# The loop over eight heads, written out on every engine with constant waits and fixed addresses

## The diff under test

Each engine's loop over the heads becomes a loop of Python, so that all eight heads stand in the program one after another. Every wait has a constant, every address is fixed, and the increments of `settle` inside the heads are dropped. Order and operands of the arithmetic stay as they were.

```diff
--- before.py
+++ after.py
@@ -361,16 +361,14 @@
 
                 sp.wait_ge(s.dv_ready if on_vector(c) else s.dp_ready, nth(h, c))
                 at = h * NK + 2 * c
-                src = s1d.rearrange("a p n -> (a p) n")[at:at + 2] if isinstance(h, int) else \
-                    s1d.rearrange("a p n -> (a p) n")[bass.ds(at, 2)]
+                src = s1d.rearrange("a p n -> (a p) n")[at:at + 2]
                 sp.dma_start(sp_sb[:, c % NS], src[:, 0:WIDE].unsqueeze(0).broadcast_to([NK, 2, WIDE])
                              ).then_inc(sp_in[c % NS], 16)
 
             def next_table(h, g):
 
                 sp.wait_ge(s.w_used, NW + (h - 1) * 2 * CH + (g + 1) * GRP)
-                src = table[h * NTG + g].rearrange("(j i) c k -> i j (c k)", j=2) if isinstance(h, int) else \
-                    table[bass.ds(h * NTG + g, 1)].rearrange("o (j i) c k -> (o i) j (c k)", j=2)
+                src = table[h * NTG + g].rearrange("(j i) c k -> i j (c k)", j=2)
                 sp.dma_start(tab_sb[:, g].rearrange("p c k -> p (c k)"), src).then_inc(tab_in[g], 16)
 
             def head_in(h, first, last):
@@ -382,10 +380,8 @@
                     if c % GRP == 0 and c >= CH and not last:
                         next_table(h + 1, g - NTG // 2)
 
-            head_in(0, True, False)
-            with sp.Fori(1, H - 1) as h:
-                head_in(h, False, False)
-            head_in(H - 1, False, True)
+            for h in range(H):
+                head_in(h, h == 0, h == H - 1)
 
             sp.wait_ge(s.w_used, NW + H * 2 * CH)
             sp.dma_start(moew, moe_w).then_inc(s.in_moe_w, 16)
@@ -510,12 +506,11 @@
             def add(h, c):
                 pool.wait_ge(sp_in[c % NS], 16 * (h * (2 * CH // NS) + c // NS + 1))
                 pool.wait_ge(s.w_ready, 2 * (h * 2 * CH + c) + 2)
-                settle(pool)
-                tt(d_sb[:, c % ND].unsqueeze(1), sp_sb[:, c % NS].unsqueeze(1), s0t[:, bass.ds(h, 1), :],
+                tt(d_sb[:, c % ND].unsqueeze(1), sp_sb[:, c % NS].unsqueeze(1), s0t[:, h:h + 1, :],
                    ALU.add).then_inc(s.dp_ready, 1)
 
             pool.wait_ge(s.tr0_read, NTILE + 2)
-            with pool.Fori(0, H) as h:
+            for h in range(H):
                 for c in range(2 * CH):
                     if not on_vector(c):
                         add(h, c)
@@ -662,7 +657,7 @@
             def head_weights(h):
 
                 act.wait_ge(s.vw_done, 2 * h + 1)
-                nc.scalar.copy(wst[:].unsqueeze(1), wqo_sb[:, bass.ds(h, 1), :]).then_inc(s.wst_ready, 1)
+                nc.scalar.copy(wst[:].unsqueeze(1), wqo_sb[:, h:h + 1, :]).then_inc(s.wst_ready, 1)
 
             def queries_out(h, a, q=6):
                 act.wait_ge(s.q_done, 2 * h + a + 1)
@@ -705,7 +700,7 @@
             def first_in_psum(h):
 
                 act.wait_ge(s.dv_ready, NS // VEC_EVERY + h * VCH)
-                nc.scalar.copy(s0_ps, s0t[:, bass.ds(h, 1), :].rearrange("p o (a n) -> p (o a) n", a=2)).then_inc(s.s0_there, 1)
+                nc.scalar.copy(s0_ps, s0t[:, h:h + 1, :].rearrange("p o (a n) -> p (o a) n", a=2)).then_inc(s.s0_there, 1)
 
             def exps(h, before):
                 for c in range(2 * CH):
@@ -722,7 +717,7 @@
             act.wait_ge(s.in_wqo, 16)
             act.wait_ge(s.trz_read, NTILE + 2)
             exps(0, None)
-            with act.Fori(0, H - 1) as i:
+            for i in range(H - 1):
                 exps(i + 1, i)
             head_weights(H - 1)
             for step in (queries_out, prob_exps, values_out, probs_out):
@@ -983,7 +978,7 @@
 
                 dve.wait_ge(s.vw_done, 2 * h + 1)
                 dve.wait_ge(s.acc0_done, h + 1)
-                zh = zbc[:, bass.ds(h, 1), :]
+                zh = zbc[:, h:h + 1, :]
                 half = NB // 2 * (T - 1)
                 nc.vector.tensor_tensor(kvh[:, 0:2, 1:T], ps[:, 4, 0:half].rearrange("p (b t) -> p b t", b=2),
                                         zh[:, :, 0:half].rearrange("p o (b t) -> p (o b) t", b=2), ALU.mult).then_inc(s.acc_read, 1)
@@ -1048,7 +1043,7 @@
 
             dve.wait_ge(s.rq_zero, 1)
             head(0, None)
-            with dve.Fori(0, H - 1) as i:
+            for i in range(H - 1):
                 head(i + 1, i)
             normed_kv(H - 1)
             for step in (mask_scores, prob_sums, to_residual):
@@ -1250,7 +1245,6 @@
             def queries(h, a, q=6):
                 if a == 0:
                     pe.wait_ge(s.wst_ready, h + 1)
-                    settle(pe)
                 lo, hi = HALF_T[a]
                 mm(ps[0:D, q, 0:2 * T], wst[0:D], x2t[:, lo:hi], start=True, stop=True).then_inc(s.q_done, 1)
 
@@ -1328,7 +1321,7 @@
             pe.sem_inc(s.res_att, 1)
             pe.sem_inc(s.vw_done, 1)
             pe_head(0, None)
-            with pe.Fori(0, H - 1) as i:
+            for i in range(H - 1):
                 pe_head(i + 1, i)
             for step in (queries, key_scores, values, turn_probs, output):
                 for a in range(2):
```

## The computation

```python
def _L0_ffn_ref(x, Wq_pk, pk_keys, Wq, keys_table, values_table, Wo):
    DIM, HEADS, NUM_KEYS, PK_TOPK, FINAL_TOPK, P = 64, 8, 64, 16, 16, 2
    NUM_KV = NUM_KEYS ** 2

    def _pk(x, Wq_pk, pk_keys):
        b, n, _ = x.shape
        q = (x @ Wq_pk).reshape(b, n, P, HEADS, DIM // 2).transpose(2, 0, 1, 3, 4)
        sim = jnp.einsum('pbnhd,pkhd->pbnhk', q, pk_keys)
        scores, idx = jax.lax.top_k(sim, PK_TOPK)
        index = (idx[0][..., :, None] + (idx[1] * NUM_KEYS)[..., None, :]).reshape(b, n, HEADS, -1)
        score = (scores[0][..., :, None] + scores[1][..., None, :]).reshape(b, n, HEADS, -1)
        final_scores, pk_idx = jax.lax.top_k(score, FINAL_TOPK)
        final_indices = jnp.take_along_axis(index, pk_idx, axis=-1)
        return jax.nn.softmax(final_scores, axis=-1), final_indices
    b, n, d = x.shape
    q = (x @ Wq).reshape(b, n, HEADS, DIM) * DIM ** (-0.5)
    kv_scores, indices = _pk(x, Wq_pk, pk_keys)
    ind = indices + (jnp.arange(HEADS) * NUM_KV)[None, None, :, None]
    k = jnp.einsum('bnhk,bnhkd->bnhd', kv_scores, keys_table[ind])
    v = jnp.einsum('bnhk,bnhkd->bnhd', kv_scores, values_table[ind])
    sim = jnp.einsum('bihd,bjhd->bhij', q, k)
    sim = jnp.where(jnp.tril(jnp.ones((n, n), dtype=bool)), sim, -jnp.finfo(sim.dtype).max)
    out = jnp.einsum('bhij,bjhd->bhid', jax.nn.softmax(sim, axis=-1), v)
    return out.transpose(0, 2, 1, 3).reshape(b, n, HEADS * DIM) @ Wo
```

## The kernel as it stood

| | before |
|---|---|
| median of three runs | 665.71 us (665.52 to 667.21) |
| the profiled execution | 667.13 us, span 665.3 us |
| PE busy | 565.3 us (85%) |
| DVE busy | 482.2 us (72%) |
| POOL busy | 417.1 us (63%) |
| ACT busy | 393.7 us (59%) |
| DMA queues, hardware_dynamic | 122.08 MB, 56.7% of 16 engines |

### Profiler output for the unedited kernel

How to read it: one execution, slowest core, us unless ns; L and a number is a source line. 1 busy time by engine, 2 the same in 40 slices (tenths; PEclk the granted TensorE clock), 3 DMA queues, 4 the chain that set the end, 5 groups by cost and what they waited for, 6 DMA issues and landing times.

```text
span 665.3 us, 10829 instructions
## 1 busy us (share of the span) xinstructions
PE 565.3 (85%) x2046; PEld 320.9 (48%) x2046; DVE 482.2 (72%) x1514; ACT 393.7 (59%) x862; POOL 417.1 (63%) x345
## 2 busy tenths in 40 slices
PE   3347567654999999999999999999999999879496
PEld 1021245443544555556556556555555555545232
DVE  2445999994777888888888888888978987653511
ACT  2312223233778778879788788788787787531131
POOL 3760021114999989898898898898898898200000
PEclk9997566566899999999999999999999999959578
DMA  6000000008899999998898998888998983200000
GB/s 202 0 0 0 0 1 1 0 1 305 267 309 315 315 306 274 282 296 273 299 293 275 297 285 272 312 279 284 298 281 278 299 242 118 79 0 1 0 0 12
DMA packets 48101, 122.30 MB, mean 184 GB/s; under 512 B 5456, under 2 KB 6128, under 8 KB 47952
## 3 DMA queue, kind: packets, MB, share of 16 engines
q1 hardware_dynamic: 48080, 122.08, 56.7%
HBM read 120.28 MB, written 1.77 MB: 183 GB/s over the span
## 4 chain that ended last, share of the span: by engine, by line
PE 68%; DVE 16%; issue 4%; DMA 4%; ACT 4%; POOL 3%; SPq 0%; DVEq 0%; POOLq 0%; ACTq 0%
PE ps L1241 45%; POOL rings L514 3%; DMA sp_sb<-s1d 3%; DVE kv L885 2%; PE ps L1351 2%; DVE zbc L321 2%; PE ps L1255 2%; DVE rings L876 2%; DVE rings L891 2%; PE ps L1268 1%; PE ps L1265 1%; PE ps L283 1%; PE ps L1400 1%; PE ps L289 1%; PE ps L1276 1%
## 5 line engine op out<-in xcount | busy, mean ns | idle before, releaser
L514 POOL TENSOR_TENSOR rings<-sp_sb,s0t 128x770 f32<-128x770 f32 x224 | 371.1, 1692 | 36.3 <-DVE rings L979 32.6
L1241 PE MATMUL ps<-rings,tab_sb 128*128 128x384 f32 (+1 forms) x1024 | 354.2, 496 | 3.9 <-DVE rings L979 3.9
L715 ACT ACTIVATE ps<-rings,eps_sb 128x384 f32<-128x384 f32 (+1 forms) x512 | 279.1, 577 | 76.6 <-DVE rings L979 51.7
L979 DVE SCALAR_TENSOR_TENSOR rings<-rings,ps 128x384 f32<-128x384 f32 (+1 forms) x512 | 267.7, 553 | 68.7 <-ACT ps L715 55.5
L1241 PEld LDWEIGHTS ps<-rings,tab_sb 128*128 128x128 f32 x1024 | 186.5, 191 | 142.6 <-DVE rings L979 42.2
L502 POOL TENSOR_TENSOR rings<-rings,cut 128x1024 f32<-128x1024 f32 (+1 forms) x7 | 11.8, 1681 | 84.0 <-DVE ez L944 84.0
L1198 PE MATMUL ps<-const_sb,rings 128*128 128x128 f32 (+1 forms) x49 | 12.1, 423 | 23.1 <-POOL rings L502 23.1
L321 DVE RECIPROCAL zbc<-zbc 64x386 f32<-64x386 f32 (+4 forms) x9 | 20.6, 2286 | 15.4 <-ACT zbc L309 15.3
L972 DVE TENSOR_TENSOR rings<-sp_sb,ps 128x770 f32<-128x770 f32 x32 | 30.4, 950 | 0.0
L1161 PE MATMUL ps<-m_sb,xst 64*128 64x512 f32 x24 | 22.6, 1096 | 3.0 <-issue 3.0
L1198 PEld LDWEIGHTS ps<-const_sb,rings 128*128 128x128 f32 (+1 forms) x49 | 9.6, 222 | 30.0 <-POOL rings L502 29.8
(11 more groups left out here) (262 smaller groups left out, 620.1 us busy)
## 6 DMA issues: line engine op xcount, KB each, us to landing
sp_sb<-s1d SPq DMA_DIRECT2D x256, 385.0 KB, 4.5
tab_sb<-in_table SPq DMA_DIRECT2D x64, 256.0 KB, 4.8
s1d<-kv SPq DMA_DIRECT2D x1, 1540.0 KB, 5.9
s0t<-in_moe_w SPq DMA_DIRECT2D x1, 1280.0 KB, 5.4
zbc<-in_pkw SPq DMA_DIRECT2D x1, 256.0 KB, 3.0
wqo_sb<-in_wqo SPq DMA_DIRECT2D x1, 256.0 KB, 3.2
const_sb<-in_const SPq DMA_DIRECT2D x1, 224.5 KB, 2.8
out<-rest SPq DMA_DIRECT2D x2, 96.5 KB, 2.2
```

What stands on the lines that cost most here:

```text
L514: tt(d_sb[:, c % ND].unsqueeze(1), sp_sb[:, c % NS].unsqueeze(1), s0t[:, bass.ds(h, 1), :], ALU.add).then_inc(s.dp_ready, 1)
L715: nc.scalar.activation(ps[:, a, 0:hi - lo], d_sb[:, c % ND, lo:hi], ACT.Exp, bias=eps_sb[:, 2:3]).then_inc(s.e_ready, 1)
L979: nc.vector.scalar_tensor_tensor(w_sb[:, c % NW, lo:hi], d_sb[:, c % ND, lo:hi], 0.0, ps[:, a, 0:hi - lo], ALU.is_ge, ALU.mult).then_inc(s ...
L1241: last = mm(ps[:, 4 + a, 0:hi - lo], tab_sb[:, c // GRP, c % GRP], w_sb[:, c % NW, lo:hi], start=(c == 0), stop=(c == 2 * CH - 1))
```

## On the chip

Run time went up by 1.0%.

The changed kernel takes 672.64 us (median of four runs, 671.8 to 673.2) where the kernel before, beside it, took 665.62 us (665.07 to 667.21). The ratio is 1.0101, with a 95% interval from 1.0080 to 1.0121: slower by 1.0%. The prediction was 665.0 us, no change.

The account below looks back on a forecast made before the run. The prediction took TensorE to bound the seven looped heads (0 to 0.3 us gain) and GpSimd to pace head 0 (0.5 to 1.4 us); about 0.7 us off 665.7 us gave 665.0 us, range 662.5 to 669.0 us.

Parts of the forecast that it names:

- TensorE bounds the loop, and this change has nothing to gain on it: Seven looped heads, 213 to 572 us: TensorE's matmuls busy 358.74 of 359.00 us, so at most 0.26 us to give back.
- On the other engines the change costs nothing: Seven looped heads: faster GpSimd, ScalarE or VectorE would only wait for TensorE's buffers; these heads worth 0 to 0.3 us.
- Head 0 gives 0.5 to 1.4 us back on GpSimd: Head 0, paced by GpSimd's adds: dropping registers between 28 adds may give 0.02 to 0.05 us each.
- The strongest way to be slower: Seven written-out heads fetched as new code, two late fetches of about 1 us each, ending at 679 us; slower 0.23.

## Review

### Why the prediction was wrong

The main cause lies in the handshake of ScalarE (exponential into a PSUM bank) and VectorE (mask product out of it). Each of the two has two waits in front of one instruction of each chunk, one of them for something freed long ago. In the records of the kernel before, the wait that ends last sits on the instruction itself (all 223 products and 222 exponentials of the first block in the seven rounds); in those of the changed kernel it sits, for the same 223 and 222, on a standalone wait ahead of the instruction. That put 0.070 us on VectorE's side and 0.060 us on ScalarE's in the turn shown, so one turn, from one chunk's product to the next one's, went from 1.207 to 1.335 us, past the 1.294 us that TensorE needs for a chunk. TensorE then ran dry behind ScalarE's exponentials for the attention, which interrupt the turns twice a round; it lost 0.42 us a half round on average (0.37 to 0.73), 5.9 us over the seven rounds. With nothing but these two waits written in the other order, the change took 666.43 us beside 666.01 us for the kernel before (ratio 0.9998, interval 0.9978 to 1.0018); with only ScalarE and VectorE written out, the kernel before took 673.44 us.

**TensorE bounds the loop, and this change has nothing to gain on it: right.** Without registers and with the waits in a good order the kernel is as fast as before. A round takes 51.31 us against 51.30 us, so the register operations and branches of all five engines cost nothing that a round shows. The evidence for it was weaker than it looked, though. The prediction took TensorE's 0.26 us of idle time in the seven heads for proof; the changed kernel, which loses 5.9 us there, reads as busy just as long (358.68 us of 359, beside 358.74), because a late pass stays hidden behind the modelled end of the one before.

**On the other engines the change costs nothing: the step that failed.** The prediction read slack from busy time (VectorE 298 and ScalarE 287 of 359 us), took it that the change makes these engines faster, and held that a faster one "would only wait for TensorE's buffers"; so it put the seven heads at a gain of 0 to 0.3 us. They lost 5.9 us. Taking registers out made the two engines later, not earlier. And the 17 to 20% of idle time was not slack: it was mostly time in which the two waited for each other (ScalarE 47.6 us, VectorE 41.1 us in the kernel before), not for TensorE's buffers. They stand in a closed loop of exponential, hand-over, product, hand-over, 0.585 + 0.032 + 0.555 + 0.035 = 1.207 us, which left 0.087 us a chunk, 7%, to catch up after each pause. The change took 0.128 us, more than there was. With the order put right on VectorE alone, the turn was 1.267 us and the kernel took 668.85 us: slower still, although the turn was shorter than TensorE's chunk, since the margin also has to make up for a pause of 1.6 us in each half round.

The trace of the kernel before already showed the longer turn: head 0 was written out on both engines, with the same standalone waits (`e_ready` stands by itself ahead of 31 of VectorE's 32 first-block products from 165 to 213 us), and there the products of two chunks in a row started at 201.548 and 202.885 us, a turn of 1.337 us. It cost little in that head, where GpSimd sets the pace with 1.66 us an add.

**Head 0 gives 0.5 to 1.4 us back on GpSimd: mis-sized.** It gave 0.02 us (48.06 to 48.04 us), and an add took 1.66 us before and after. No run shows the 0.02 to 0.05 us an add that the prediction put in its sum: all 73 register, branch and semaphore operations of GpSimd's records among the 33 adds of head 0 ran while an add was at work (one at 202.74 us, within the add from 201.80 to 203.39 us).

**The strongest way to be slower was late code, ending at 679 us: the right side for the wrong reason.** Instruction packets did go from 21 to 46, but the kernel with its waits in the other order fetched the same 46 and lost nothing that could be measured. The stalls also fell on the same passes in every half round. At most some 0.6 of the 5.9 us, in three half rounds that lost more than the rest, could be late code; that is not shown. The prediction's "about 1 us each" was an estimate of a wait for code, and no run shows such a wait; the 21 packets of the kernel before took 0.31 to 1.23 us each.

**The range, 662.5 to 669.0 us, missed the 672.64 us** because it held only small effects on either side of a saturated TensorE and no cost on a closed loop between two other engines, which here was 5.9 us.

### What to carry to other kernels

Where two waits stand before one instruction, look in the trace's records which of them sits on it. Here, with constants, the wait written last stood by itself: with the one that ends last written last, all 223 products and 222 exponentials had it on a standalone wait and the kernel took 672.64 us; with it written first, it sat on the instruction, the standalone wait for what was long free ended within an earlier instruction in 222 of 222 records of VectorE and 220 of 222 of ScalarE, and the kernel took 666.43 us. Before calling an engine off the critical path, add up the closed loops it stands in, durations and hand-overs, and compare a turn with the pace of the bounding engine (here 1.207 us, then 1.335 us, beside 1.294 us); the busy share did not show this margin. A stretch of the program that is already written the new way, as head 0 was here, can show the turn before anything is built (1.337 us). Where an engine reads as 100% busy with modelled ends, count what it issued in a fixed stretch of time (1375 passes against 1400), or compare starts.

### What was not expected of the hardware

With a standalone wait between the release and the instruction, the instruction came 0.070 us later on VectorE and 0.060 us later on ScalarE: from the end of an exponential to its product it took 0.032 us with the wait on the instruction and 0.102 us with the standalone one, and from a product to the next exponential 0.035 us and 0.095 us. The register operations that wait for what was long free cost nothing of this kind: 222 of 222 on VectorE and 220 of 222 on ScalarE ended within an earlier instruction, as one of VectorE that ran 11.083 us after the round's query matmul, while the engine's earlier product (10.983 to 11.541 us) was still at work.

A TensorE pass that came late for its operand cost more than its delay. With the order of the waits swapped on VectorE alone, one chunk in each of the 14 half rounds had its first pass start 0.055 to 0.056 us behind the end of its product, and in all 14 the next pass followed 0.43 us behind it; before, it was 0.33 us in all 14. This was most of the loss, 0.10 of 0.13 us.
